# 28 matmuls with an unused result behind the attention's projection, in the last phase of a fused attention and feed-forward kernel

## The chip, the cores and the metric

The kernel runs on one core of a Trainium2 chip. The metric is the device time of one execution in microseconds, as the median of several runs. TensorE's clock has two levels here, 1.2 and 2.4 GHz; the profile gives the granted clock as a share of the full one, 0.50 or 1.00.

## The reference

Eight batches of 512 rows with 128 features go through one attention block of 16 heads and one feed-forward block, each with a layernorm before and after and a residual:

```python
x = x + _layernorm(_L0_attn_ref(_layernorm(x), W_q, W_k, W_v, W_o, W_down_kv, W_up_k, W_up_v))
x = x + _layernorm(_L0_ffn_ref(_layernorm(x), w_gate, w_up, w_down))
```

```python
def _L0_attn_ref(x, ...):
    q = x @ W_q
    latent_kv = (x @ W_k + x @ W_v) @ W_down_kv
    k_rec, v_rec = latent_kv @ W_up_k, latent_kv @ W_up_v      # 16 heads of 8
    scores = einsum('bhqd,bhkd->bhqk', qh, k_rec) / sqrt(d)
    scores = scores * exp(-0.01 * abs(t[:, None] - t[None, :]))
    out = einsum('bhqk,bhkd->bhqd', softmax(scores), v_rec)
    return out.reshape(b, s, d) @ W_o

def _L0_ffn_ref(x, w_gate, w_up, w_down):                      # hidden size 384
    return (silu(x @ wg.T) * (x @ wu.T)) @ wd.T
```

## The kernel before

Every engine runs through phases p = -2 to 8 (over_phases), and in a phase through 32 slots n. In phase p the scores, the softmax and the weighted sum of batch p are computed (att), with the preparation of batches p + 1 and p + 2 (load, pre) and the end of batch p - 1 (post: projection, residual, feed-forward network, layernorms) put in between, at slots that the tables PRE, NEXT, ATT and POST give. What runs in a phase is decided by runs(p). In phase 8, where ends(p) is true, only post is left: the end of batch 7, with no attention beside it. The engines work from semaphores; each engine takes its own instructions in the order of the program.

TensorE's part is pe_phase. Its jobs of POST in phase 8, in order, are oT (four transposes of the last weighted sum, L480), aT (four transposes of the attention's output, L480), y (four matmuls with W_o, the projection, L511), x1T (four transposes of the normalised residual, L480), then gate0, gate1, up0, gate2, up1, up2 (fp32 matmuls of 512 columns, L517) and four down jobs of three matmuls each (L521). In the profile each fp32 matmul stands as two records, so six of L517 are three matmuls. In phase 8 the gate and up results go to banks of their own (ffn_bank), so that none of these jobs waits for the reading of another.

Between y and x1T stand, on other engines: ScalarE's copy of y to yn (L611), VectorE's sums and moments (L667, L685 to L689), GpSimd's inverse root (L833), the application of the norm by VectorE and GpSimd (L675, L839), the residual on VectorE (L805), and the same sums, root and application again for the second layernorm. Behind x1T, ScalarE copies it (L613); ScalarE then computes a tanh for each gate (L615), VectorE two operations for each of the three hidden parts (L742 and L747), and the down matmuls wait for all three.

The accumulator of the weighted sum, o_acc, is one PSUM bank. ScalarE copies it to o_sb at slot 0 of phase 8 (L593) and counts o_copied, 32 with that copy. It isn't used after that. shift_rows is a bf16 tile of 128 x 128 that holds ones in four rows and zeros otherwise; parts is a bf16 tile that holds a piece of the queries' and keys' split of an earlier batch.

Of the kernel before, what the change touches and what calls it, by code (L numbers as in the profile page):

```python
# [34 lines left out]
NG = H // HG  # L35
# [42 lines left out]
def ends(p):  # L78

    return p == B  # L80
# [9 lines left out]
def jobs_of(p, n):  # L90

    return [(kind, i) for slot, kind, i in jobs(p) if slot == n]
# [7 lines left out]
def job_number(p, kind, i=0):  # L100

    def phases(first):
        return min(max(p - first, 0), B)
    before = len(PRE) * phases(-2) + len(NEXT) * phases(-1) + len(ATT) * phases(0) + len(POST) * phases(1)
    return before + [(k, m) for _, k, m in jobs(p)].index((kind, i)) + 1
# [11 lines left out]
def wait(eng, sem, n):  # L117

    if n > 0:
        eng.wait_ge(sem, n)  # L120


def sandwich(nc, x, w_q, w_k, w_v, w_o, w_dkv, w_uk, w_uv, w_gate, w_up, w_down, out):
    with ExitStack() as ctx:
        def sb(name, shape, dt=F32):
            return ctx.enter_context(nc.sbuf_tensor(name, shape, dt))

        def psum(name, shape):
            return ctx.enter_context(nc.psum_tensor(name, shape, F32))

        def sem(name):
            return ctx.enter_context(nc.semaphore(name))
# [7 lines left out]
        o_acc = psum("o_acc", [P, S])  # L140
# [8 lines left out]
        parts = sb("parts", [P, 3, 4, S], BF16)  # L149
# [27 lines left out]
        shift_rows = sb("shift_rows", [P, P], BF16)  # L177
# [49 lines left out]
        exp_done, pv_done, o_copied = sem("exp_done"), sem("pv_done"), sem("o_copied")  # L227
# [6 lines left out]
        def ffn_bank(p, kind, i):  # L234

            if kind == "down":
                return score[:, i // 2, i % 2, 0:P] if ends(p) else work[:, 0:P]
            if not ends(p):
                return work[:]
            return rowscore[:, int(kind == "up"), :] if i == 2 else score[:, i, int(kind == "up"), :]  # L240
# [163 lines left out]
        def pe_phase(pe, p, par):  # L404
# [28 lines left out]
            def shift(n):  # L433

                g, kt, pair = n // GS, n % GS // 2, n % 2
                pe.wait_ge(fixed, SLOTS * p + n + 1)
                keys = slice(P * kt, P * kt + P)
                for e in range(2):
                    rows = side(e, ALL_ROWS)
                    mm = pe.matmul(score[:, n % 2, e, keys], shift_rows[rows, :],  # L440
                                   q_op[par][rows, FORM_A, 2 * g + pair, keys], start=False, stop=True, skip_group_check=True)
                mm.then_inc(shifted, 1)

            def row_scores(n, tile):

                gg, tiles = max_tiles(p, n)
                batch, g = (par if gg < NG else nxt), gg % NG
                for i in tiles[tile:tile + 1]:
                    if i == 0:
                        pe.wait_ge(operands_in[g], 16 * DMAS_IN * (p + 1 + gg // NG))  # L450
                    wait(pe, rowscore_used, (NG * p + gg) * HG * T + i - 1)
                    h, qt, e = 2 * g + i // GS, i % GS // 2, i % 2
                    rows = side(e, ROWS)
                    pe.matmul(rowscore[:, e, :], q_op[batch][rows, FORM_A, h, P * qt:P * qt + P],  # L454
                              k_op[batch][rows, KEY_A, h, :], start=True, stop=True).then_inc(rowscore_ready, 1)

            def weighted(n):

                v = v_op[par] if n >= 0 else v_op[nxt]
                g, kt = n % SLOTS // GS, n % GS // 2  # L460
                pe.wait_ge(exp_done, SLOTS * p + n + 2)
                if kt == 0:
                    wait(pe, o_copied, NG * p + g)
                for i in range(HG):
                    mm = pe.matmul(o_acc[32 * i:32 * i + 32, :], v[:, kt, g * HG + i, :],  # L465
                                   probs[:, (n + i // 2) % 4, i % 2, :], start=kt == 0, stop=kt == T - 1)
                mm.then_inc(pv_done, 1)

            def turn_weights():

                for m in range(3):
                    pe.wait_ge(dequantised, m + 1)
                    for k in range(J):
                        mm = pe.transpose(score[:, 1, m, P * k:P * k + P] if m < 2 else o_acc[:, P * k:P * k + P],
                                          w_raw[:, m, P * k:P * k + P], ident[:])
                    mm.then_inc(turned, 1)

            def turn(src):
                for t in range(T):
                    mm = pe.transpose(work[:, P * t:P * t + P], src(t), ident[:])  # L480
                return mm

            def job(kind, i):

                before = job_number(p, kind, i) - 1
                if ends(p) and kind in ("gate", "up"):
                    before = job_number(p, "x1T")
                elif ends(p) and kind == "down":
                    before = job_number(p, "down", 0) - 1
                wait(pe, job_read, before)  # L490
                if kind == "xT":
                    pe.wait_ge(normed[0], 2 * (j + 1))
                    mm = turn(lambda t: xn[:, t, :])
                elif kind in "qk":
                    w = wq_sb[:] if kind == "q" else wkv_full[:, 0, :]
                    mm = pe.matmul(work[:], w, xn_t[par][:], start=True, stop=True)  # L496
                elif kind == "v":
                    for t in range(T):
                        mm = pe.matmul(work[:, P * t:P * t + P], xn_t[nxt][:, P * t:P * t + P], wkv_full[:, 1, :],
                                       start=True, stop=True)  # L500
                elif kind == "maxT":
                    pe.wait_ge(rowscore_used, HG * T * (NG * p + i + 1))
                    mm = pe.transpose(work[0:HG * T, 0:P], row_max[:, i % 2, :], ident[:])
                elif kind == "oT":
                    pe.wait_ge(o_copied, NG * (p - 1 if i == 3 else p) + i + 1)
                    mm = turn(lambda t: o_sb[:, P * t:P * t + P])
                elif kind == "aT":
                    mm = turn(lambda t: attn[:, t, :])
                elif kind == "y":
                    for t in range(T):  # L510
                        mm = pe.matmul(work[:, P * t:P * t + P], attn_t[:, P * t:P * t + P], wo_sb[:],  # L511
                                       start=True, stop=True)
                elif kind == "x1T":
                    pe.wait_ge(normed[2], 2 * p)
                    mm = turn(lambda t: x1n[:, t, :])
                elif kind in ("gate", "up"):
                    mm = pe.matmul(ffn_bank(p, kind, i), wffn[:, 0 if kind == "gate" else 1, i, :], x1n_t[:],  # L517
                                   start=True, stop=True)
                else:
                    for k in range(J):  # L520
                        mm = pe.matmul(ffn_bank(p, kind, i), hid[:, k, P * i:P * i + P], wffn[:, 2, k, :],  # L521
                                       start=k == 0, stop=k == J - 1)
                mm.then_inc(job_done, 1)
# [8 lines left out]
            for n in range(SLOTS):  # L532

                row_scores(n, 1)
                if att:
                    shift(n)
                    if n + 1 < SLOTS:
                        scores(n + 1)
                if n % 2 == 0 and (att if n else post):
                    weighted(n - 2)  # L540
                for kind, i in jobs_of(p, n):
                    job(kind, i)
                if p == -1 and n == 8:
                    turn_weights()
                if n + 1 < SLOTS:
                    row_scores(n + 1, 0)
                for kind, i in jobs_of(p, n + .5):
                    job(kind, i)
# [387 lines left out]
```

## Time and profile before

| | |
|---|---|
| median of 3 runs | 672.83 us (670.4 to 674.73) |
| the profiled execution | 671.91 us |
| its span | 670.0 us |
| mean granted clock of TensorE | 0.908 |
| TensorE busy | 553.7 us (83%) |
| VectorE busy | 528.5 us (79%) |
| ScalarE busy | 356.6 us (53%) |
| GpSimd busy | 268.8 us (40%) |

The span is the time from the first to the last instruction of the profiled execution; 1.9 us of its time lie around it. PE is TensorE's matmul, PEld its weight load, DVE is VectorE, ACT is ScalarE, POOL is GpSimd. All positions are microseconds from the start of the span. Phase 8 begins at about 633. A record of a matmul reaches from its issue to its modelled end, so records of a series overlap; the distance of their starts is what one adds.

### The profile page before, as it was taken

The numbers are of one execution on the slowest core, as the hardware profiler recorded it, in microseconds if no ns is written. First come the engines' busy times: TensorE is split into PE (matmuls) and PEld (weight loads), VectorE is DVE, ScalarE is ACT, GpSimd is POOL, SyncE is SP. The second block draws the span as 40 slices with busy tenths as digits, with TensorE's granted clock in tenths as the row PEclk, the third lists the DMA queues.
The fourth block names the chain that finished last, engine by engine and source line by source line (L and its number), as shares of the span: only waits on it lengthen the run. The fifth ranks groups of instructions, "written<-read, shape, count | busy, mean of one in ns | idle before, by whom it ended". The sixth has DMA issues, their size and how long they took to land.

```text
span 670.0 us, 11614 instructions
## 1 busy us (share of the span) xinstructions
PE 553.7 (83%) x4048; PEld 223.2 (33%) x4048; DVE 528.5 (79%) x1791; ACT 356.6 (53%) x444; POOL 268.8 (40%) x284
## 2 busy tenths in 40 slices
PE   3357988789998998898989999899888888888835
PEld 1211323243333433433344334333343334322322
DVE  3669769988888988888898978898879888875334
ACT  2430456556654665566555665466556655547611
POOL 4000136016744476247813773449422322224131
PEclk9975679988997999899997999799989999889958
DMA  3474833553153232634074406333443400100000
GB/s 93 135 163 114 227 84 80 178 112 74 25 187 82 66 95 94 170 73 96 2 233 100 86 14 197 87 79 69 144 110 65 95 2 2 33 2 18 1 16 16
DMA packets 54266, 58.94 MB, mean 88 GB/s; under 512 B 6592, under 2 KB 41472, under 8 KB 54208
## 3 DMA queue, kind: packets, MB, share of 16 engines
q1 hardware_dynamic: 53648, 56.36, 32.5%
q0 software_dynamic: 560, 1.84, 0.9%
q8 instruction: 32, 0.52, 0.3%
q14 instruction: 26, 0.21, 0.1%
HBM read 30.26 MB, written 27.26 MB: 86 GB/s over the span
## 4 chain that ended last, share of the span: by engine, by line
PE 56%; DVE 30%; SPq 4%; DMA 3%; issue 3%; ACT 3%; POOL 1%; DVEq 0%; POOLq 0%
PE o_acc L465 17%; DVE max_junk L707 16%; PE rowscore L454 10%; PE work L517 7%; PE work L480 5%; PE work L521 4%; PE score L420 3%; PE score L440 2%; DVE score L696 2%; SPq L307 2%; PE score L425 2%; DVE stats L667 2%; PE work L496 2%; PE work L511 2%; DVE hid L751 1%
## 5 line engine op out<-in xcount | busy, mean ns | idle before, releaser
L707 DVE CUSTOM_DVE_ANT_0 max_junk<-rowscore,fix_row 128x512 bf16<-128x512 f32 x512 | 335.4, 683 | 46.5 <-PE rowscore L454 44.0
L585 ACT ACTIVATE probs<-score 128x1024 f32<-128x1024 f32 x256 | 262.0, 1024 | 185.0 <-PE score L440 181.9
L454 PE MATMUL rowscore<-k_op,q_op 48*128 48x512 bf16 x512 | 171.9, 417 | 53.0 <-DVE row_max L707 45.6
L833 POOL TENSOR_TENSOR rstd<-rstd,minus_half 128x4 f32<-128x4 f32 x32 | 32.6, 1019 | 315.8 <-DVE rstd L689 315.8
L465 PE MATMUL o_acc<-probs,v_op 128*32 128x512 f32 x1024 | 147.2, 649 | 1.1 <-ACT probs L585 1.1
L696 DVE TENSOR_TENSOR score<-score,fix_key 128x256 f32<-128x256 f32 x256 | 108.8, 425 | 10.1 <-PE score L429 10.0
L454 PEld LDWEIGHTS rowscore<-k_op,q_op 48*128 48x128 bf16 x512 | 40.7, 94 | 226.9 <-DVE row_max L707 171.7
L440 PE MATMUL score<-q_op,shift_rows 50*128 50x128 bf16 x512 | 76.8, 229 | 4.6 <-DVE score L696 4.6
L429 PE MATMUL score<-q_op,k_op 48*128 48x128 bf16 x512 | 75.9, 226 | 0.0
L420 PE MATMUL score<-q_op,k_op 50*128 50x256 bf16 (+2 forms) x384 | 70.7, 286 | 1.6 <-DMA q_op<-neg_max 1.4
L425 PE MATMUL score<-q_op,k_op 50*128 50x256 bf16 (+2 forms) x384 | 66.1, 280 | 0.0
L517 PE MATMUL work<-x1n_t,wffn 128*128 128x512 f32 x84 | 47.3, 645 | 2.9 <-DVE hid L751 2.4
L860 POOL TENSOR_TENSOR th<-th,gates 128x512 f32<-128x512 f32 x21 | 26.7, 1273 | 45.1 <-ACT th L619 45.1
L707 DVE DVE_READ_ACCUMULATOR2_ANT row_max<- 128x1 f32 x512 | 41.1, 80 | 0.0
L268 POOL TENSOR_TENSOR forms<-qk,grow 128x1024 f32<-128x1024 f32 x12 | 28.4, 2364 | 26.6 <-ACT qk L601 26.6
L440 PEld LDWEIGHTS score<-q_op,shift_rows 50*128 50x128 bf16 x512 | 25.9, 95 | 34.9 <-DVE score L696 31.6
L429 PEld LDWEIGHTS score<-q_op,k_op 48*128 48x128 bf16 x512 | 33.9, 98 | 2.5 <-issue 0.2
L420 PEld LDWEIGHTS score<-q_op,k_op 50*128 50x128 bf16 x384 | 25.8, 99 | 10.5 <-issue 2.0
L751 DVE TENSOR_TENSOR hid<-th,work 128x512 f32<-128x512 f32 x21 | 14.4, 688 | 18.2 <-PE work L517 18.2
L465 PEld LDWEIGHTS o_acc<-probs,v_op 128*32 128x32 f32 x1024 | 20.6, 110 | 24.3 <-issue 20.4
L862 POOL TENSOR_TENSOR th<-th,gates 128x512 f32<-128x512 f32 x21 | 26.8, 1274 | 1.6
L480 PE MATMUL work<-ident,o_sb 128*128 128x128 f32 x128 | 23.9, 316 | 4.3 <-ACT o_sb L593 4.1
(116 smaller groups left out, 613.8 us busy)
## 6 DMA issues: line engine op xcount, KB each, us to landing
qk_rows<-parts SPq DMA_DIRECT2D x32, 384.0 KB, 3.3
q_op<-qk_rows SPq DMA_DIRECT2D x64, 192.0 KB, 3.9
k_op<-qk_rows SPq DMA_DIRECT2D x64, 192.0 KB, 4.7
qk_rows<-parts SPq DMA_DIRECT2D x32, 256.0 KB, 3.4
qk_rows<-parts SPq DMA_DIRECT2D x32, 128.0 KB, 3.2
x_in<-L_attn_x SPq DMA_DIRECT2D x8, 256.0 KB, 2.8
q_op<-neg_max SPq DMA_DIRECT2D x128, 4.0 KB
x_res<-L_attn_x SPq DMA_DIRECT2D x8, 256.0 KB, 4.7
```

What stands on the lines that cost most here:

```text
L420: pe.matmul(score[:, n % 2, e, after], k_op[par][rows, KEY_A, h, keys], q_op[par][rows, FORM_A, h, after], start=True, stop=True, skip_gro ...
L425: pe.matmul(score[:, n % 2, e, before], k_op[par][rows, KEY_B, h, keys], q_op[par][rows, FORM_B, h, before], start=True, stop=True, skip_g ...
L429: mm = pe.matmul(score[:, n % 2, e, keys], k_op[par][rows, KEY_A, h, keys], q_op[par][rows, FORM_A, h, keys], start=True, stop=False, skip ...
L440: mm = pe.matmul(score[:, n % 2, e, keys], shift_rows[rows, :], q_op[par][rows, FORM_A, 2 * g + pair, keys], start=False, stop=True, skip_ ...
L454: pe.matmul(rowscore[:, e, :], q_op[batch][rows, FORM_A, h, P * qt:P * qt + P], k_op[batch][rows, KEY_A, h, :], start=True, stop=True).the ...
L465: mm = pe.matmul(o_acc[32 * i:32 * i + 32, :], v[:, kt, g * HG + i, :], probs[:, (n + i // 2) % 4, i % 2, :], start=kt == 0, stop=kt == T - 1)
L480: mm = pe.transpose(work[:, P * t:P * t + P], src(t), ident[:])
L517: mm = pe.matmul(ffn_bank(p, kind, i), wffn[:, 0 if kind == "gate" else 1, i, :], x1n_t[:], start=True, stop=True)
L585: nc.scalar.activation(probs[:, n % 4], score[:, n % 2], ACT.Exp, scale=SCORE_SCALE).then_inc(exp_done, 1)
L696: nc.vector.tensor_tensor(block_, block_, fix_key[:, None, :].broadcast_to([P, 2, P]), ALU.mult).then_inc(fixed, 1)
L707: nc.vector.tensor_tensor_reduce(out=max_junk[:, e, :], in0=rowscore[:, e, :], in1=fix_row[:, first:first + S], scale=1.0, scalar=-3.0e38, ...
L833: nc.gpsimd.tensor_tensor(rstd[which][:], rstd[which][:], minus_half[:], ALU.pow).then_inc(root_ready[which], 1)
```

## The change

A function keep_busy issues n matmuls, each with shift_rows as one operand and 512 bf16 columns of parts as the other, all into the same PSUM bank, each starting and ending its own accumulation. In phase 8, behind job y, TensorE waits until o_copied is 32 and issues 28 of them into o_acc. Nothing reads o_acc afterwards, and none of the 28 counts a semaphore.

```diff
+            def keep_busy(n, bank):
+
+                for _ in range(n):
+                    pe.matmul(bank, shift_rows[:], parts[:, 0, 0, :], start=True, stop=True)
+
             def turn_weights():
...
                 for kind, i in jobs_of(p, n):
                     job(kind, i)
+                    if ends(p) and kind == "y":
+                        pe.wait_ge(o_copied, NG * p)
+                        keep_busy(28, o_acc[:])
                 if p == -1 and n == 8:
```

TensorE's last instructions before the change, from the transposes of the attention's output (attn) on:

```order
L480 MATMUL work<-ident,attn 128x128 x4
L511 MATMUL work<-wo_sb,th 128x128 x4
L480 MATMUL work<-ident,x_res 128x128 x4
L517 MATMUL score<-x1n_t,wffn 128x512 x3
L517 MATMUL rowscore<-x1n_t,wffn 128x512
```

The same place of the changed kernel, whose lines are numbered 5 higher from there on:

```order
L485 MATMUL work<-ident,attn 128x128 x4
L516 MATMUL work<-wo_sb,th 128x128 x4
L472 MATMUL o_acc<-parts,shift_rows 128x512 x28
L485 MATMUL work<-ident,x_res 128x128 x4
L522 MATMUL score<-x1n_t,wffn 128x512 x3
L522 MATMUL rowscore<-x1n_t,wffn 128x512
```

The 28 stand between the projection and the transposes of x1T; nothing else has moved on TensorE, and nothing on the other engines.

## Rows read from the trace of the kernel before

**Rows 1.** The page: granted TensorE clock in 40 slices, shares of the last-ended chain

```profile
PEclk9975679988997999899997999799989999889958
...
PE 56%; DVE 30%; SPq 4%; DMA 3%; issue 3%; ACT 3%; POOL 1%; DVEq 0%; POOLq 0%
```

**Rows 2.** Chain that ended last, from 641: start us, us, what

```profile
639.03 2.09 PE work L511 x8
...
641.14 0.60 ACT yn L611
...
650.10 1.10 PE work L480 x4
...
651.86 5.01 PE score L517 x6
656.87 0.87 PE rowscore L517 x2
...
657.76 0.61 ACT gates L615
...
659.59 0.69 DVE hid L747
660.28 0.04 issue
660.33 2.96 PE score L521 x24
```

**Rows 3.** Stretches of the last phase: busy us by engine, PEclk, DMA

```profile
632.50:635.76 3.26, 1.34 (x12) 0.34 (x11) 1.07 (x8) 1.61 (x2) 1.93 (x4) 1.00 0.00 0
...
639.03:641.12 2.09, 2.07 (x8) 1.77 (x8) 0.00 (x0) 0.00 (x0) 0.02 (x1) 0.50 0.42 129
641.12:650.10 8.98, 0.00 (x1) 0.03 (x1) 5.00 (x25) 0.59 (x1) 3.92 (x6) 0.50 0.00 0
...
651.86:656.24 4.38, 4.38 (x5) 1.85 (x6) 0.69 (x1) 1.16 (x2) 0.00 (x0) 0.50 0.00 0
656.26:663.29 7.03, 6.12 (x32) 3.90 (x30) 4.14 (x8) 1.41 (x5) 0.00 (x0) 1.00 0.00 0
663.29:666.48 3.19, 0.00 (x0) 0.00 (x0) 1.57 (x9) 0.27 (x1) 1.70 (x3) 1.00 0.00 0
```

**Rows 4.** Timeline of TensorE, 384-column bf16 matmuls and their successors at full clock

```profile
620.37 0.33 PE L420 MATMUL score<-q_op,k_op 50*128 50x384 bf16 x2
620.53 0.22 PE L429 MATMUL score<-q_op,k_op 48*128 48x128 bf16 x2
```

**Rows 5.** The same at half clock

```profile
584.59 0.53 PE L420 MATMUL score<-q_op,k_op 50*128 50x384 bf16 x2
584.91 0.32 PE L429 MATMUL score<-q_op,k_op 48*128 48x128 bf16 x2
```

**Rows 6.** The page's groups: bf16 weight loads of 128 columns

```profile
L420 PEld LDWEIGHTS score<-q_op,k_op 50*128 50x128 bf16 x384 | 25.8, 99 | 10.5 <-issue 2.0
```

**Rows 7.** Timeline of TensorE, four transposes and 512-column fp32 matmuls

```profile
631.81 0.66 PE L480 MATMUL work<-ident,o_sb 128*128 128x128 f32 x4
...
650.10 1.08 PE L480 MATMUL work<-ident,x_res 128*128 128x128 f32 x4 [9.00 <-POOL x_res L839]
...
656.70 1.02 PE L517 MATMUL rowscore<-x1n_t,wffn 128*128 128x512 f32 x2
657.56 1.02 PE L517 MATMUL score<-x1n_t,wffn 128*128 128x512 f32 x2
```

**Rows 8.** Stretches around other changes of the granted clock, columns as in rows 3

```profile
37.62:41.84 4.22, 0.01 (x1) 0.00 (x0) 2.44 (x3) 3.30 (x6) 0.00 (x0) 1.00 0.99 206
205.69:209.09 3.40, 2.15 (x16) 0.51 (x16) 3.37 (x18) 2.12 (x3) 2.32 (x5) 1.00 0.79 193
209.11:215.92 6.81, 6.70 (x38) 3.34 (x40) 4.57 (x20) 2.63 (x3) 5.30 (x8) 0.50 0.23 58
584.58:587.97 3.39, 3.39 (x24) 0.91 (x24) 1.75 (x6) 1.80 (x3) 2.57 (x4) 0.50 0.00 0
```

**Rows 9.** Timeline of VectorE, operations of the hidden parts

```profile
656.31 0.69 DVE L742 SCALAR_TENSOR_TENSOR th<-th,score 128x512 f32<-128x512 f32 x1 [1.02 <-ACT th L615]
657.00 0.69 DVE L747 TENSOR_TENSOR hid<-th,score 128x512 f32<-128x512 f32 x1
```

## The prediction

> **What bounds the kernel now.** I read the page first: the engine shares, the row of TensorE's granted clock over 40 slices, and the shares of the chain that ended last [rows 1]. Over the whole span TensorE and VectorE share the chain (PE 56%, DVE 30%), and the clock row shows that the granted clock is not full everywhere: the last slices stand at 5, 8 and lower where the main part stands at 9 and 10. So the second thing I read is the chain of waits through the last 30 us, phase p = 8, which has nothing else to overlap with: one batch's projection, two layernorms and the feed-forward network, strictly one after the other [rows 2]. TensorE finishes the projection at 641.12. Then ScalarE copies it, VectorE and GpSimd normalise, and TensorE's next work, the four transposes of x1T, starts at 650.10. From there the chain is: transposes 1.10, copy, the gate and up matmuls from 651.86, the last gate's tanh at 657.76, VectorE until 660.28, the down matmuls from 660.33. Between 641.12 and 650.10 nothing on the chain is TensorE's.
>
> The third view is the busy time and the granted clock of chosen stretches [rows 3]. Full speed (2.4 GHz) stands in the row as 1.00, half speed (1.2 GHz) as 0.50. The clock is full until 635.76, in a stretch where TensorE is busy only 1.34 us of 3.26, and then half. It is half through the projection, through the idle 8.98 us, and for the first 4.38 us of the gate and up matmuls; it rises at 656.25 with TensorE busy without a gap since 651.86. From there it is full to the end of the down matmuls and falls only at 666.49, 3.2 us after the last of them. So 5.5 us of TensorE work on the chain, the x1T transposes and the first gate and up matmuls, run at half clock.
>
> **What the change does there.** It puts 28 matmuls of 512 bf16 columns between the projection and x1T. Their wait on o_copied is for a copy that ScalarE made before the oT transposes, long past. They read and write nothing that anyone waits for, but TensorE is in order, so x1T stands behind all 28. Nothing is removed, no DMA is added, and the work before 641.12 is the same. There are two terms: what the block costs if it isn't over by 650.10, and what the clock gives back behind it.
>
> **Term 1, the length of the block.** No row has a full-array bf16 matmul of 512 columns in a series. The nearest are the score matmuls of 384 bf16 columns: at full clock the pair's successor starts 0.16 us after it [rows 4] (620.37 to 620.53), which is 0.417 ns a column and 0.213 us for 512; at half clock it is 0.32 us [rows 5] (584.59 to 584.91), so 0.427 us. A weight load of 128 bf16 columns is 0.099 us [rows 6]. At 512 columns the gate matmuls start 0.86 us apart with two loads each [rows 7] and four times 0.213 is 0.85, so loads are hidden there, and I take 0.213 and 0.427. The lower bound is the same. The upper bound is an exposed load: 0.31 and 0.53. A far end is one fp32 record of the gate matmuls, 0.86 / 2 = 0.43 at full clock.
>
> The Trainium skill (TensorE: Matmul & The Clock Gate, section "Back-to-back issue gap") gives about 131 ns a matmul for a sustained stream of 512 columns. By it the block below would end at 646.4 instead of 648.3, and the clock would have 3.7 us of idleness to survive instead of 1.8; the rows at 0.16 us for 384 columns speak against it.
>
> When does the clock rise? Dense work starts with the projection at 639.03 (2.07 us busy of 2.09) and with the change goes on without a gap. In the trace the clock rose 4.38 us after dense work began at 651.86 [rows 3], after 3.39 us of dense work at 587.98, and at its slowest after 6.81 us at 98% busy at 215.92 [rows 8]. From 639.03 that is 642.4 at the earliest, 643.4 by the middle row; from 641.12 by the slowest 647.9. I take 643.4. Then 2.28 / 0.427 = 5.3 matmuls are slow, 22.7 x 0.213 = 4.8 us follow, and the block ends at 648.3, 1.8 us before x1T's operands are there: cost nothing, hidden by VectorE's and GpSimd's 8.98 us. With the latest rise it is 15.9 slow ones and 12.1 x 0.213 = 2.6, end 650.5: 0.4 us late. With exposed loads (4.3 slow, 23.7 x 0.31) it ends at 650.7: 0.6 late. The far end (0.43) ends near 654: about 4 late.
>
> **Term 2, what the clock gives back.** x1T takes 1.08 us at half clock; the same four transposes took 0.66 at full clock [rows 7]: 0.42 less. The gate and up matmuls: the order is gate0, gate1, up0, gate2, up1, up2. What the chain waits for is gate2, finished at 657.72, which is 5.86 after 651.86. At full clock a matmul starts every 0.86 and the last takes 1.02 [rows 7]: 3 x 0.86 + 1.02 = 3.60, so 2.26 less. Is another engine then the bound? First tanh at 1.02 to 1.64 behind the first start, second 1.88 to 2.50, VectorE's three operations on gate0, gate1, up0 at 0.69 each [rows 9] end by 3.9; gate2's tanh ends at 4.2. So VectorE is free in time, and the stretch from gate2's end to the down matmuls stays 660.33 - 657.72 = 2.61. The down matmuls are at full clock already. The sum is 0.42 + 2.26 = 2.7 us. The lower bound of the gain is nothing, when the clock falls again in between.
>
> **The sum.** The profiled execution took 671.91 (span 670.0 and 1.9 around it), 0.9 under the median of 672.83. 671.91 - 2.7 = 669.2 for it; against the median 672.83 - 2.7 = **670.1**. That is 0.4%; about 1% is what a measurement of this kernel can tell from no change, and its three runs alone lie 4.3 us apart.
>
> **Rivals.** *The clock rises and falls again before the gate matmuls.* Behind the block come 1.8 us idle, 0.66 of transposes, 0.7 idle for ScalarE's copy: 0.7 busy of 3.2. For it speaks 632.50 to 635.76, a like stretch behind which the clock fell, and 205.69 to 209.09, 2.15 busy of 3.40, behind which it fell too [rows 3, 8]. Against it, the clock stayed full through 4.2 us without a matmul from 37.62 to 41.84 [rows 8], and through 3.2 us behind 663.29. If it falls, the gate matmuls start at half clock again and it rises some 4.4 us later as now: gain 0 to 0.4, so 672.8. The Trainium skill (same page, section "HAM oscillation — how this bites in real kernels") tells of just this: bursts that are short beside the waits between them are throttled anew each time. By that rule the time is this rival's 672.8; of the four rows named here two bear it out and two do not.
>
> *The block doesn't raise the clock, and overruns.* The change then doesn't do what it is for. All 28 at 0.427 are 12.0 us, end 653.1, x1T 3.0 us late: 672.83 + 3.0 = 675.8. It decides from 8.98 / 28 = 0.32 us a matmul on. The three dense stretches in the rows all ended at full clock, so I give it little. If the clock rises only at the block's end, 3.0 - 2.7 leaves +0.3.
>
> *No effect by where the clock happens to stand.* Behind 37.62 the fall came 4.2 us after the last work, behind 632.50 it came in the middle of sparse work [rows 3, 8], so it need not lie at the same instruction in each execution, and one in which it lies elsewhere in the last phase has less to win, between 0 and 2.7. The middle gives 671.5.
>
> **How the numbers follow.** Clock kept to the gates (670.1): 0.5. Falls again (672.8): 0.25. In between by executions (671.5): 0.15. Overrun (673 to 675.8): 0.1. The range reaches from 670.1 less the half-spread of the runs, about 1.8, to 672.8 plus a little over 1: **668.3 to 673.9**. Faster by over 1% would need 666.1, which no case reaches: 0.02. Slower by over 1% needs 679.6: 0.01. Within 1%: 0.97.
>
> **What would show it.** In the profile after: the 28 end by about 648 to 650 and x1T's idle time before it is ended by GpSimd, not by TensorE (term 1); the granted clock goes to 1.00 between 642.4 and 645.5 and is 1.00 in the stretch of the gates; x1T takes 0.66; gate2's tanh starts 3.6 instead of 5.9 behind the first gate matmul (term 2); the distance from the projection's end to the last down matmul shrinks from 22.2 to 19.5 us. Wrong if the clock row shows 0.50 again over the gates, if x1T waits on the block, or if VectorE instead of gate2 ends the wait.

## The result, and the profile after

Over 22 runs of each the kernel before takes 670.48 us in the median (664.55 to 674.73) and the changed one 666.87 (661.19 to 670.92). The ratio is 0.9942, with a 95% interval of 0.9917 to 0.9968: by the ratio the changed kernel is 3.9 us faster, between 2.1 and 5.6; the two medians are 3.6 us apart. The forecast was 2.7 us less, from 672.83 to 670.1, with a range of 668.3 to 673.9. The measured time lies below it, and so does 667.8, which is 670.48 less the forecast's own 2.7.

The stretches of the changed kernel's last phase, the same views as [rows 3]. The columns are the stretch and its length, busy us (and instructions) of PE, PEld, DVE, ACT and POOL, the granted clock, the DMA share and GB/s:

```profile
632.62:634.71 2.09, 2.07 (x8) 1.96 (x10) 0.00 (x0) 0.00 (x0) 0.03 (x1) 0.50 0.42 129
634.71:636.20 1.49, 1.29 (x4) 0.46 (x4) 0.85 (x4) 0.59 (x1) 0.00 (x0) 0.50 0.00 0
636.22:641.55 5.33, 5.33 (x25) 2.25 (x23) 3.47 (x20) 0.00 (x0) 2.03 (x4) 1.00 0.00 0
641.55:643.69 2.14, 0.01 (x2) 0.03 (x1) 0.66 (x2) 0.00 (x0) 1.89 (x3) 1.00 0.00 0
643.69:644.99 1.30, 0.63 (x4) 0.39 (x4) 0.00 (x0) 0.58 (x1) 0.00 (x0) 1.00 0.00 0
644.99:651.29 6.30, 5.42 (x12) 2.20 (x12) 3.86 (x6) 1.79 (x3) 0.00 (x0) 1.00 0.00 0
```

The projection (first row) is at half clock as before. The clock rises at 636.2, 3.6 us after the projection began and 1.5 us into the block. The rest of the block runs at full clock until 641.55, TensorE idles 2.14 us, and the clock stays at 1.00 over that, the x1T transposes and the gate and up matmuls. The timeline of TensorE in the same kernel:

```profile
632.62 2.07 PE L516 MATMUL work<-wo_sb,th 128*128 128x128 f32 x8 [0.67 <-ACT th L616]
634.91 6.64 PE L472 MATMUL o_acc<-parts,shift_rows 128*128 128x512 bf16 x27 [0.22 <-issue]
643.69 0.63 PE L485 MATMUL work<-ident,x_res 128*128 128x128 f32 x4 [2.13 <-POOL x_res L847]
644.99 2.84 PE L522 MATMUL score<-x1n_t,wffn 128*128 128x512 f32 x6 [0.68 <-ACT x1n_t L621]
647.67 1.02 PE L522 MATMUL rowscore<-x1n_t,wffn 128*128 128x512 f32 x2
651.30 2.94 PE L526 MATMUL score<-wffn,hid 128*128 128x128 f32 x24 [0.89 <-DVE hid L755]
```

The timeline has 27 records of the 28 matmuls; one is missing. The gap in front of x1T is ended by `POOL x_res`: x1T waits for GpSimd's normalised rows, not for the block. It takes 0.63 us instead of the 1.08 in [rows 7], and the first three gate and up matmuls 2.84 instead of 5.01 [rows 2]. From the projection's first matmul to the first down matmul it is 651.30 - 632.62 = 18.68 us; before, 660.33 - 639.03 = 21.30. So the last phase gives 2.62 us.

But the profiled executions are 9.0 us apart (spans 670.0 and 661.0), and 6.4 us of that lie ahead of the last projection, where the two programs are the same. The first two attention phases as stretches, first of the kernel before, then of the changed one:

```profile
67.00:134.90 67.90, 58.47 (x445) 19.67 (x440) 56.00 (x185) 36.43 (x40) 19.98 (x15) 0.86 0.53 141
134.90:207.20 72.30, 65.13 (x506) 26.46 (x504) 62.22 (x220) 42.75 (x53) 34.76 (x33) 0.95 0.38 99
```

```profile
67.20:130.80 63.60, 55.35 (x445) 19.23 (x440) 55.98 (x185) 36.32 (x40) 19.95 (x15) 0.90 0.56 152
130.80:200.20 69.40, 62.48 (x508) 25.65 (x504) 62.16 (x220) 42.80 (x53) 34.75 (x33) 1.00 0.40 102
```

The same numbers of instructions, at a clock of 0.86 and 0.95 in the first execution and of 0.90 and 1.00 in the second, take 140.2 and 133.0 us. Whether that belongs to the change or to the execution is what the experiments had to tell, beside the mechanism itself.

### The profile page after: what moved, and what is told of

Read it like the earlier page. It is cut to its first block, busy times and chain, and to the rows that moved or that the text cites. A ratio compares the mean times of both kernels' runs of the same rounds, so it can differ in the third digit from the quotient of the medians.

```text
span 661.0 us, 11669 instructions
## 1 busy us (share of the span) xinstructions
PE 552.4 (84%) x4075; PEld 223.3 (34%) x4076; DVE 528.3 (80%) x1791; ACT 356.1 (54%) x444; POOL 268.4 (41%) x284
## 4 chain that ended last, share of the span: by engine, by line
PE 55%; DVE 31%; SPq 4%; issue 3%; DMA 3%; ACT 3%; POOL 1%; DVEq 0%; POOLq 0%
DVE max_junk L715 17%; PE o_acc L465 16%; PE rowscore L454 10%; PE work L522 7%; PE work L485 4%; PE work L526 4%; PE score L420 3%; DVE score L704 3%; PE score L440 2%; SPq L307 2%; DVE stats L675 2%; PE score L425 2%; PE work L501 2%; PE work L516 2%; DVE hid L759 1%
## 5 line engine op out<-in xcount | busy, mean ns | idle before, releaser
L465 PE MATMUL o_acc<-probs,v_op 128*32 128x512 f32 x1024 | 145.1, 640 | 1.1 <-ACT probs L593 1.1
L420 PE MATMUL score<-q_op,k_op 50*128 50x256 bf16 (+2 forms) x384 | 69.3, 283 | 0.4 <-DMA q_op<-neg_max 0.2
L425 PE MATMUL score<-q_op,k_op 50*128 50x256 bf16 (+2 forms) x384 | 65.5, 279 | 0.0
```

The source lines that it names most:

```text
L420: pe.matmul(score[:, n % 2, e, after], k_op[par][rows, KEY_A, h, keys], q_op[par][rows, FORM_A, h, after], start=True, stop=True, skip_gro ...
L425: pe.matmul(score[:, n % 2, e, before], k_op[par][rows, KEY_B, h, keys], q_op[par][rows, FORM_B, h, before], start=True, stop=True, skip_g ...
```

## The experiments

Every experiment was timed beside the kernel before, and each has one profile. This table is worked out from the profiles, in microseconds. A phase runs from its first exp (the first record of probs) to the next phase's; the phases are counted from 0, so the first two are 0 and 1. "Projection to down" is from the projection's first matmul to the first down matmul of the last phase.

| kernel | first two attention phases | phases 2 to 6 | phase 7 to the end | projection to down |
|---|---|---|---|---|
| before | 140.2 | 358.5 | 104.2 | 21.30 |
| e8_before_again | 133.7 | 358.5 | 104.2 | 21.11 |
| e12_before_null | 137.9 | 358.6 | 104.2 | 21.37 |
| after | 133.0 | 359.2 | 101.6 | 18.68 |
| e1_again | 135.7 | 358.6 | 101.7 | 18.68 |
| e11_after_again | 141.8 | 358.5 | 101.7 | 18.69 |
| e2_8_columns | 133.1 | 358.5 | 104.2 | 21.09 |
| e6_12 | 136.6 | 363.9 | 104.2 | 21.23 |
| e3_36 | 138.9 | 358.6 | 101.7 | 18.68 |
| e4_56 | 140.9 | 357.1 | 100.0 | 20.66 |
| e5_no_gaps | 136.3 | 360.4 | 99.9 | 17.77 |
| e10_starts_only | 137.7 | 355.0 | 101.6 | 21.09 |
| e7_phase_starts | 136.0 | 353.4 | 95.9 | 17.77 |
| e9_more_fill | 134.5 | 347.4 | 97.4 | 17.76 |

### The kernel before and the changed one, again

The programs are those of before and after, unchanged.

> The kernel before once more, for a second profile. Theory: its last phase has the same clock (half from the oT transposes to 4.4 us into the gates) and takes 21.3 us from the projection to the down matmuls, within 0.3; what differs between executions is the length of the first two attention phases, 63.5 to 68.5 and 69.5 to 72.4 us in five profiles. Rival (the last phase differs as much as the first two): it differs by 1 us or more.

> The kernel before against itself, which sizes what a ratio near 1 is worth here. Theory: 1.000, off by up to 0.3% since executions differ by 8 us in the first two attention phases; the last phase unchanged.

> The changed kernel once more, to size the gain and to see whether the clock is kept in another execution. Theory (clock): the last phase is 2.6 us shorter, as in its first profile (18.68 instead of 21.30 us from the projection's first matmul to the first down matmul), so 2.6 us less than the kernel before, about 0.4%. Rival (the gain also comes from the first phases, which were 6.4 us shorter in that profile): the gain is 4 us or more again and the eight attention phases are shorter than before once more. Second rival (clock falls again before the gates in part of the executions): this profile shows 0.50 over the gate matmuls and a gain near 1.

> The changed kernel a third time, beside the kernel before on the same chip. Theory: the last phase is 2.6 us shorter in each execution, and the rest of the first measurement's 3.9 is the luck of the first two attention phases: a ratio near 0.996. Rival (the gain is really 3.9): near 0.994.

Measured against the runs of the kernel before beside them: e8_before_again 0.9953 (0.9918 to 0.9987, 8 runs), e12_before_null 0.9991 (0.9953 to 1.0029, 12 runs), e1_again 0.9952 (0.9927 to 0.9978), e11_after_again 0.9949 (0.9913 to 0.9985). The kernel before against itself, with the same program, once came out 0.5% faster, with an interval that leaves out 1. So a ratio with such an interval doesn't by itself tell a gain of 0.4% from none, and the case for the change rests on the profiles.

The profiles tell more. x1T in the second and third profile of the kernel before (one row of each):

```profile
643.57 1.09 PE L480 MATMUL work<-ident,x_res 128*128 128x128 f32 x4 [8.99 <-POOL x_res L839]
```

```profile
648.11 1.09 PE L480 MATMUL work<-ident,x_res 128*128 128x128 f32 x4 [9.00 <-POOL x_res L839]
```

and in the second and third of the changed kernel:

```profile
646.13 0.63 PE L485 MATMUL work<-ident,x_res 128*128 128x128 f32 x4 [2.31 <-POOL x_res L847]
```

```profile
652.31 0.63 PE L485 MATMUL work<-ident,x_res 128*128 128x128 f32 x4 [2.27 <-POOL x_res L847]
```

Three times of three the last phase is at half clock there without the block and at full clock with it, and from phase 7 to the end it is 104.2 us without and 101.6 to 101.7 with it. The rivals in which the clock falls again before the gates, always or in some executions, did not occur in these three profiles of the changed kernel. The first two attention phases are 140.2, 133.7 and 137.9 us without the block, 133.0, 135.7 and 141.8 with it: both the shortest and the longest are executions of the changed kernel. So the 6.4 us of the first pair of profiles are of the execution, not of the change.

The length of the first two phases goes with the falls of the clock in them. From 80 us on, the clock stands at half in them for 0 us in after, e2_8_columns and e8_before_again (133.0, 133.1 and 133.7 us), for 6.8 in e1_again (135.7), 10.2 in e12_before_null (137.9), 13.7 in the first profile of the kernel before (140.2) and 17.1 in e11_after_again (141.8). No run changed these falls alone, so this is an agreement in seven profiles and not an experiment. It isn't only the first two phases either: e6_12, e5_no_gaps and e4_56 have the same instructions as the kernel before up to phase 8, and their phases 2 to 6 take 363.9, 360.4 and 357.1 us instead of 358.5. In e6_12 the clock was at half for 17 us without a break, from 204.3 to 221.3; in e4_56 phase 5 took 69.5.

### 28 matmuls that do almost nothing

```diff
-                    pe.matmul(bank, shift_rows[:], parts[:, 0, 0, :], start=True, stop=True)
+                    pe.matmul(bank[:, 0:8], shift_rows[:], parts[:, 0, 0, 0:8], start=True, stop=True)
```

> The same 28 matmuls at the same place, each with 8 columns instead of 512, so almost no TensorE work is added. Theory (clock): the block ends in under 2 us, TensorE then idles about 7 us, the granted clock stays 0.50 until the gates have run for some us, the last phase is as long as before (21.3 us from the projection to the down matmuls), and the time is that of before within 0.3%. Rival (the gain comes from the code that is added, its layout or its fetching, not from TensorE's activity): the time is about 4 us less, as with the change.

Ratio 0.9977 (0.9941 to 1.0014), and phase 7 to the end 104.2 us, as without a block. Stretches of its last phase: the projection, the 28 matmuls, the idle time, x1T, the gates until the clock rises.

```profile
632.08:634.16 2.08, 2.08 (x15) 2.02 (x16) 0.00 (x0) 0.00 (x0) 0.00 (x0) 0.50 0.43 130
634.16:635.22 1.06, 0.72 (x28) 0.63 (x24) 0.41 (x3) 0.58 (x1) 0.00 (x0) 0.50 0.00 0
635.23:643.14 7.91, 0.00 (x0) 0.03 (x1) 4.58 (x24) 0.00 (x0) 3.92 (x6) 0.50 0.00 0
643.14:644.24 1.10, 1.08 (x4) 0.69 (x4) 0.00 (x0) 0.00 (x0) 0.00 (x0) 0.50 0.00 0
644.90:648.87 3.97, 3.96 (x5) 1.85 (x6) 0.69 (x1) 0.74 (x2) 0.00 (x0) 0.50 0.00 0
```

The same number of instructions at the same place, 1 us of TensorE's time instead of 7: the clock stays at half and nothing is gained in the last phase. The theory stands; the added code by itself gives nothing there. The ratio alone wouldn't settle it, since its interval reaches to the rival's 0.994; the profile does.

### Fewer and more matmuls

```diff
-                        keep_busy(28, o_acc[:])
+                        keep_busy(12, o_acc[:])
```

with 12 in e6_12, 36 in e3_36 and 56 in e4_56.

> 12 matmuls instead of 28. Theory (clock): dense work lasts from the projection's start about 2.1 + 1.5 + 8.4 x 0.213 = 5.4 us, the clock rises as with 28, but then TensorE idles 5.7 us and it falls before x1T: the gates start at half clock, the last phase is as long as before or at most 0.4 us shorter. Rival (once raised it stays until the gates): 2.6 us shorter, as with 28.

Ratio 1.0019 (0.9990 to 1.0048). The stretches: end of the block at half and at full clock, the idle time, x1T, the gates.

```profile
643.28:644.62 1.34, 1.13 (x3) 0.45 (x3) 0.69 (x4) 0.59 (x1) 0.00 (x0) 0.50 0.00 0
644.64:646.60 1.96, 1.95 (x9) 0.69 (x7) 0.77 (x7) 0.00 (x0) 1.02 (x1) 1.00 0.00 0
646.60:651.44 4.84, 0.00 (x0) 0.00 (x0) 3.18 (x15) 0.00 (x0) 2.23 (x5) 1.00 0.00 0
652.26:653.36 1.10, 1.09 (x4) 0.69 (x4) 0.00 (x0) 0.00 (x0) 0.00 (x0) 0.50 0.00 0
654.02:658.27 4.25, 4.25 (x5) 1.85 (x6) 0.69 (x1) 1.03 (x2) 0.00 (x0) 0.50 0.00 0
```

12 matmuls raise the clock just as 28 do. It then survives 4.84 us of idleness and is at half again before x1T, 0.8 us too early; the whole gain is lost. Raising the clock isn't enough, the block has to reach near enough to the work that is to profit. This is what the Trainium skill describes (TensorE: Matmul & The Clock Gate, section "HAM oscillation — how this bites in real kernels"): a burst that is shorter than the wait behind it is throttled anew. The trace agrees for 12 matmuls, with 5.4 us from the projection's start to the block's end and 5.67 us from there to x1T. With 28 matmuls the burst is 8.9 us and the wait 2.13, which isn't the page's case, and the clock stays.

> 36 matmuls of 512 columns instead of 28. Theory (clock): they end 1.7 us later, at about 0.4 us before x1T's operands when the clock rises as in the changed kernel's profile, so the clock is kept in every execution; the last phase is 2.6 us shorter than before, the time 0 to 1.5 us less than with 28, depending on how often 28 lose the clock. If the clock rises late x1T waits up to 1.5 us. Rival (the block itself costs): each further matmul adds 0.2 us, so +1.7 us against 28.

Here the block reaches to 0.51 us ahead of x1T. The timeline of TensorE:

```profile
640.60 8.26 PE L472 MATMUL o_acc<-parts,shift_rows 128*128 128x512 bf16 x35 [0.22 <-issue]
649.37 0.64 PE L485 MATMUL work<-ident,x_res 128*128 128x128 f32 x4 [0.51 <-POOL x_res L847]
```

The last phase is exactly that of 28 (18.68 us, 101.7 to the end). The expected further gain needed executions in which 28 lose the clock, and there are none among the profiles. The ratio is 1.0019 (0.9970 to 1.0067), which leaves out the 0.996 that the profile gives. But the medians of the same runs are 664.21 us and 668.37 for the kernel before beside it, 4.2 us less. The two ways to compare lie further apart than the effect, so the times of this run are evidence neither for nor against a gain; why they differ is open. The rival of a cost for each matmul is wrong by the profile, as long as the block ends in time.

> 56 matmuls, twice the block. Theory: TensorE is in order, so 1.5 us at half clock and 52.4 x 0.213 = 11.2 us end 12.7 us behind the projection, x1T starts 3.7 us late; the clock is kept, which gives 2.6 back: 1.1 us slower than before. Rival (unused matmuls don't hold the ones behind them up): no slower than with 28.

Ratio 1.0023 (0.9995 to 1.0050). Here the block doesn't end in time. A stretch with the block, and TensorE's timeline:

```profile
635.80:647.80 12.00, 11.93 (x56) 5.54 (x57) 5.00 (x25) 0.58 (x1) 3.92 (x6) 1.00 0.07 23
```

```profile
634.60 1.16 PE L516 MATMUL work<-wo_sb,th 128*128 128x128 f32 x8 [0.68 <-ACT th L616]
...
647.69 0.60 PE L485 MATMUL work<-ident,x_res 128*128 128x128 f32 x4
```

In this execution the projection was at full clock already (1.16 us instead of 2.07), so all 56 were: 11.93 us, 0.213 each. x1T has no idle time ahead of it and starts 11.9 us behind the projection instead of 9.0, 2.9 late. From the projection's first matmul to the down matmuls that is 20.66 instead of 18.68: 2.9 late less 0.9 of the faster projection. A delay of 2.9 us is more than the 2.6 that the clock gives: the gain is given back. The delay is smaller than the expected 3.7, since no matmul of the block was slow. The expected 1.1 us slower lie within the ratio's interval. The 100.0 us of this kernel in the table are no gain of the block: in this execution the clock didn't fall at the start of phase 7 nor ahead of the projection.

### No gap in the last phase

```diff
+                if ends(p) and n == 0:
+                    pe.wait_ge(rowscore_used, B * NG * HG * T)
+                    keep_busy(5, rowscore[:, 0, :])
                 if n % 2 == 0 and (att if n else post):
                     weighted(n - 2)
+                if ends(p) and n == 0:
+                    keep_busy(3, rowscore[:, 0, :])
...
                     if ends(p) and kind == "y":
-                        pe.wait_ge(o_copied, NG * p)
-                        keep_busy(28, o_acc[:])
+                        keep_busy(38, rowscore[:, 0, :])
...
                 for kind, i in jobs_of(p, n + .5):
                     job(kind, i)
+                    if ends(p) and kind in ("oT", "aT"):
+                        keep_busy(3, rowscore[:, 0, :])
```

> Unused matmuls in every TensorE gap of the last phase up to x1T: 5 before the last weighted sum, 3 ahead of each of the transposes oT and aT and of the projection, 38 behind it, all into the rowscore bank. Theory (clock): the clock doesn't fall in the sparse stretch ahead of the projection, so oT, aT and the projection run at full clock too: about 0.3, 0.45 and 0.95 us less, 1.7 beside the 2.6 of the changed kernel; from the last attention phase's end to the end of the span 4.3 us less than before. Rival (matmuls placed ahead of waiting work delay it): each group costs up to 0.1 to 0.6 us where it isn't over in time, and the sum is no better than with 28.

Ratio 0.9935 (0.9907 to 0.9962). TensorE's timeline:

```profile
633.97 0.63 PE L485 MATMUL work<-ident,o_sb 128*128 128x128 f32 x4
634.44 0.81 PE L472 MATMUL rowscore<-parts,shift_rows 128*128 128x512 bf16 x3
635.27 0.66 PE L485 MATMUL work<-ident,attn 128*128 128x128 f32 x4
635.77 0.81 PE L472 MATMUL rowscore<-parts,shift_rows 128*128 128x512 bf16 x3
636.61 1.16 PE L516 MATMUL work<-wo_sb,th 128*128 128x128 f32 x8
```

The clock doesn't fall in the last phase until 661.4, behind the down matmuls, and the next real matmuls start within 0.04 us of the end of each group of three. From phase 7 to the end it is 99.9 us, 4.3 less than the kernel before, as expected, and 1.7 less than the changed one.

### The falls in the attention phases

In each profile of the kernel before the clock falls at the start of each attention phase from the third on [rows 8, the stretch behind 205.69], and a phase takes 71.7 us; where no fall stands it takes 69.5. One phase of the kernel before with such a fall:

```profile
207.20:279.00 71.80, 65.05 (x510) 26.87 (x504) 62.42 (x220) 43.02 (x54) 39.32 (x40) 0.95 0.36 101
```

The next kernels fill TensorE's gaps there too. e7_phase_starts is e5_no_gaps with:

```diff
             if att:
                 scores(0)
+            if att and p > 0:
+                wait(pe, job_read, job_number(p - 1, "oT", 2))
+                keep_busy(3, work[:])
             row_scores(0, 0)
...
                 row_scores(n, 1)
+                if att and p > 0 and n == 0:
+                    keep_busy(2, work[:])
```

e10_starts_only is the kernel before with these lines alone. e9_more_fill is e7_phase_starts with:

```diff
+                if att and n in (3, 11):
+                    wait(pe, job_read, job_number(p, "maxT", 1 if n == 3 else 2))
+                    pe.matmul(work[:, 0:2 * P], ident[:], wffn[:, 0, 0:2, :].rearrange("p j q -> p (j q)"),
+                              start=True, stop=True)
```

> As e5_no_gaps, and in the attention phases 1 to 7 five unused matmuls more at the phase's start (3 ahead of the first row scores, 2 ahead of the first shift), where the trace has a fall of the clock in each phase behind 205.69, 277.37, and so on. Theory (the clock costs the attention phases too): phases that take 71.7 us take 69.5, as those in which no fall stands in the traces; up to 6 x 2.2 = 13 us less than e5_no_gaps. Rival (TensorE isn't what bounds the phase, or the five delay the row scores): the phases stay at 71.7 or grow by up to 1 us each.

> The kernel before with only the five unused matmuls at the start of attention phases 1 to 7, nothing in the last phase. Theory: what e7_phase_starts gained over e5_no_gaps, 8 to 9 us, comes from here alone: 8 to 9 us less than before; the last phase is as long as before. Rival (it needs the last phase's block as well): less than 5 us.

> As e7_phase_starts, and in each attention phase one unused fp32 matmul of 256 columns (0.43 us at full clock) at the end of slots 3 and 11, where TensorE waits 0.65 us for VectorE and where e7_phase_starts still has five falls of the clock. Theory: those falls are gone or fewer, the phases that took 71.1 to 72.5 us take about 69.6, 3 to 7 us less than e7_phase_starts, near 651 us. Rival (the added matmuls hold up the row scores for which VectorE waits): the phases at 69.6 grow by 0.2 to 0.9 us each and the sum is no better.

Measured: e7_phase_starts 656.82 us (0.9827, 0.9791 to 0.9862), e10_starts_only 660.86 (0.9853, 0.9791 to 0.9915), e9_more_fill 648.03 (0.9692, 0.9644 to 0.9740), each beside the kernel before, with 6 runs of each. Two phases of e7_phase_starts, one without and one with a fall, then two of e9_more_fill:

```profile
203.10:272.60 69.50, 63.47 (x512) 25.97 (x509) 62.16 (x220) 42.85 (x53) 39.19 (x40) 1.00 0.42 104
272.60:343.80 71.20, 64.94 (x512) 26.26 (x509) 62.27 (x220) 42.80 (x54) 39.18 (x40) 0.98 0.40 102
```

```profile
201.70:271.20 69.50, 64.73 (x515) 26.57 (x513) 62.14 (x220) 42.87 (x53) 39.22 (x40) 1.00 0.40 104
271.20:340.80 69.60, 64.84 (x516) 26.57 (x513) 62.25 (x220) 42.88 (x53) 39.15 (x40) 1.00 0.42 104
```

In the page of e9_more_fill the clock row, where the kernel before has 7 to 9 in most of its slices [rows 1], reads:

```profile
PEclk9975799999999999999999999999999999989999
```

With the added work and without a fall, five phases take 347.4 us instead of 358.5. e7_phase_starts gained less than the 13 us that were possible, since its phases lost the clock at other places five times; with two more fills only the last attention phase does. e10_starts_only shows that the matmuls at the phase starts gain without the last phase's block: its ratio gives 9.9 us, its profile 3.5 us less in phases 2 to 6 and 2.6 less from phase 7 to the end, 6.1 together, and the interval holds both. What part of e7_phase_starts' gain that is stays open: by the ratios 9.9 of 11.6 us, by the profiles 6.1 of 13.4. Its last phase is as long as before (21.09), as expected. e9_more_fill beats both kernels: about 20.7 us less (0.0308 x 671.29) than the kernel before by its ratio. Against e7_phase_starts that is 9.1 us by the ratios, more than the 3 to 7 expected, and 4.5 from phase 2 on by the profiles.

That the added matmuls act through the clock here too is read from the profiles, 69.5 us without a fall and 71.7 with one. No run has them in the attention phases without their TensorE time, as e2_8_columns has the block of the last phase.

## Why the prediction was right and where it failed

**The bound of the last phase** was read rightly. It is one chain from the projection on; 5.5 us of TensorE work on it ran at half clock, and that is what changed.

**Term 1, the block.** 0.213 us a matmul at full clock: 56 in 11.93 us is 0.213. The clock was to rise 4.4 us behind the projection's start, within 3.4 to 8.9 (642.4 to 647.9); it rose at 3.6, near the early end, so 3 matmuls were slow and not 5.3. The block was to end 1.8 us ahead of x1T and ended 2.13 ahead. It cost nothing. The prediction let an overrun begin at 8.98 us of block; the 11.93 us of 56 matmuls put x1T off by the 2.9 that they are over it. The figure of about 131 ns (the Trainium skill, TensorE: Matmul & The Clock Gate, section "Back-to-back issue gap") isn't borne out by this stream.

**Term 2, what the clock gives back.** x1T was to take 0.66 and took 0.63. Gate2 was to end 3.60 behind the first gate matmul and ended 3.70 (647.67 + 1.02 - 644.99): the first three took 2.68 from start to start of the fourth, not 2.58. The rest to the down matmuls, 2.61, is 2.61 again (651.30 - 648.69): VectorE didn't become the bound. The sum was 2.7 and the last phase gives 2.62 in the first pair of profiles; the three profiles of the changed kernel have 18.68 or 18.69 us from the projection to the down matmuls, the three of the kernel before 21.11 to 21.37.

**The rivals.** A fall before the gates had 0.25, an execution with less to win 0.15. Neither came in the three profiles of the changed kernel, nor in e3_36. The first is real, though: e6_12 is that rival. The premise of the second is borne out as well: in e4_56 the fall ahead of the projection didn't come. An overrun had 0.1; it came with 56 matmuls, and not with 28 or 36.

**The sum is where it failed.** The mechanism and its size were right in the last phase; the base was not. The step reads "against the median 672.83 - 2.7 = 670.1", and the range took "the half-spread of the runs, about 1.8" on its lower side. 672.83 is the median of three runs, and 22 runs of the same kernel have their median at 670.48, with 664.55 as the lowest. The term that was mis-sized is the base, by 2.35 us, nearly as much as the effect. The measured 666.87 lies 3.2 us under the forecast 670.1: 2.35 are the base, and 0.9 are the distance of the medians, 3.6, over the 2.7. With 670.48 as the base the same widths would reach from 666.0 to 671.6 and hold 666.87. The width was mis-sized too: the three runs, 670.4 to 674.73, have a half-spread of 2.2 and not 1.8, and 2.2 wouldn't have been enough on the old base. One profile couldn't have given the median. It shows falls of the clock in the first two attention phases, but not that these differ between executions: seven profiles, three each of the two programs and e2_8_columns, have these phases between 133.0 and 141.8 us, while their phases 2 to 6 agree within 0.7. A small misreading changes nothing: the page's clock row [rows 1] has 9 as its highest digit, and 5 is the lowest at its end.

**What stays open.** The ratios of the changed kernel, 0.9942, 0.9952 and 0.9949, all lie a little below the 0.9961 that 2.62 us make, which lies within all three intervals. Nothing in the profiles has the block change anything ahead of the last phase. The kernel before against itself gave 0.9953 and 0.9991. That the first measurement's 3.9 is 2.6 and luck is likely, but it isn't shown.

## What to carry to other kernels

In this kernel's serial tail TensorE ran at half clock while other engines held the chain. Matmuls with an unused result were free there as long as they ended before the operands of the next real work, and they had to reach near to it: 28 and 36 work alike, 12 lose all and 56 give all back. Look for the same in the steady part first. Gaps of 0.2 to 0.7 us, filled in the phases that repeat, were worth about 16 us here (0.9692 against 0.9935, and 15.5 us from phase 2 on by the profiles), six times the block's 2.6. And before a forecast is set against a median of three runs, ask how far the executions of one program lie apart. A stretch of the profile between two marks of its own, here from the projection to the down matmuls, shows the 2.6 us that a ratio doesn't settle.

## What the runs showed of the hardware that wasn't expected

- Phases 2 to 6 of the kernel before take 71.7 us each in its three profiles, with the clock's fall at the same place in each, while the first takes 64 to 68 and the second 69.5 to 72.4. The same instructions took 357.1 to 363.9 us for the five phases in e4_56, e5_no_gaps and e6_12. One of the falls comes behind a stretch in which TensorE is busy 2.15 us of 3.40 [rows 8].
- TensorE without work kept full clock for 4.84 us in e6_12. In all three profiles of the kernel before it lost it ahead of the last projection, with TensorE at work now and then: 1.34 us busy of 3.26 in the first of them [rows 3].
- Four fp32 transposes take 0.63 us at full clock and 1.08 at half.
